# Attention outputs with the context rows stationary and the turned probabilities of two tiles moving, and row scales broadcast through DRAM

## The edit

The output matmul swaps its sides: a 128 x 128 chunk of the context rows is stationary, and the turned probabilities of two tiles move as 256 columns, so the result stands already as channel by row and is not transposed. The turned probabilities of a pair lie beside each other, in two pair buffers in place of three tile buffers. A pair's 24 high-part matmuls are issued in its even step, its 12 low-part ones in its odd step; a pair that straddles two batches is multiplied in two runs of 128 columns. The row scale is now a scale of columns and must stand on all partitions: the reciprocals of a pair (128 x 2) are written to DRAM, read back broadcast over the 128 partitions, and VectorE multiplies the pair in PSUM in place. The slot's bank now changes from pair to pair. Waits of the weight loads behind the loop follow.

```diff
-        W1 = sb("W1", [P, E, FF0])
-        W2 = sb("W2", [P, E, FF0 // P, C])
+        W = sb("W1_W2_turned", [P, 2 * E * FF0 + KC * P])
+        W1 = W[:, 0:E * FF0].rearrange("p (e f) -> p e f", e=E)
+        W2 = W[:, E * FF0:2 * E * FF0].rearrange("p (e k c) -> p e k c", e=E, c=C)
...
-        o_n = sb("outputs_scaled", [P, 4, C])
+        rden_all = sb("reciprocals_on_all_partitions", [P, 2, 2 * P])
...
                      (third[:, NK + 4:NK + 4 + HALF_ROW].bitcast(BF16), third[:, NK + 4 + HALF_ROW:NK + 4 + 2 * HALF_ROW].bitcast(BF16)))
-        turned = [v.bitcast(BF16).rearrange("p (a c r) -> p a c r", a=2, r=P) for v in
-                  (W1_flat[:, 2048:2048 + 2 * HALF_ROW], W2_flat[:, 0:2 * HALF_ROW], W2_flat[:, 2 * HALF_ROW:4 * HALF_ROW])]
+        turned_pair = [W[:, first:first + 2 * step].bitcast(BF16).rearrange("p (t x) -> p t x", t=2)[:, :, 0:2 * KC * P].rearrange(
+            "p t (a c r) -> p t a c r", a=2, r=P) for first, step in ((E * FF0 // 2, E * FF0 // 2), (2 * E * FF0 - KC * P, KC * P))]
+
+        def turned(tau, a):
+
+            return turned_pair[tau // 2 % 2][:, tau % 2, a]
 
         tmp, earlier, hid = (work[:, TOK * k:TOK * (k + 1)] for k in range(3))
...
+        rden_dram = nc.dram_tensor("reciprocal_rows", [PAIRS, P, 2], F32, kind="Internal").ap()
...
-        SLOT, TURNED = 6, 7
-
-        def outputs_of(tau):
-
-            return bank(6 + tau % 2, C)
+        def slot_bank(slot, n=512, p=P):
+
+            return bank(6 + (slot + 1) % 2, n, p)
+
+        def slot_of(kind, k):
+            return SLOT_OF[kind, k]
 
         def scores_of(tau):
...
+            def reciprocals_in(p):
+
+                sp.wait_ge(sem("rows_out"), 16 * (p + 2))
+                if p >= 2:
+                    sp.wait_ge(sem("o_scaled"), p - 1)
+                sp.dma_start(rden_all[:, p % 2], rden_dram[p].rearrange("r t -> (r t)").unsqueeze(0).broadcast_to([P, 2 * P])
+                             ).then_inc(sem(f"rden_in{p % 2}"), 16)
+
             for tau in range(TILES):
 
                 sp.wait_ge(sem("p_hi"), tau + 1)
-                if tau >= RING:
-                    sp.wait_ge(sem("pv_mm"), tau - RING + 1)
-                sp.dma_start_transpose(turned[tau % RING][:, 0], prob_rows[tau % RING][0]).then_inc(sem(f"turned_hi{tau % RING}"), 16)
+                if tau >= TURNS:
+                    sp.wait_ge(sem("pv_mm"), tau - TURNS + 1)
+                sp.dma_start_transpose(turned(tau, 0), prob_rows[tau % RING][0]).then_inc(sem(f"turned_hi{tau % TURNS}"), 16)
+                if tau % 2 == 0 and tau:
+                    reciprocals_in(tau // 2 - 1)
+                if tau % 2:
+                    sp.wait_ge(sem("rden"), tau + 1)
+                    sp.dma_start(rden_dram[tau // 2], rden[:, (tau - 1) % 8:(tau - 1) % 8 + 2]).then_inc(sem("rows_out"), 16)
                 sp.wait_ge(sem("p_lo"), tau + 1)
-                sp.dma_start_transpose(turned[tau % RING][:, 1], prob_rows[tau % RING][1]).then_inc(sem(f"turned_lo{tau % RING}"), 16)
+                sp.dma_start_transpose(turned(tau, 1), prob_rows[tau % RING][1]).then_inc(sem(f"turned_lo{tau % TURNS}"), 16)
...
-            def outputs(tau):
-
-                b, t = divmod(tau, BT)
-                if t == 0:
-                    pe.wait_ge(sem("cx_lo"), LOWS * (b + 1))
-                if tau >= 2:
-                    pe.wait_ge(sem("pv_out"), tau - 1)
-                if tau >= 3 and tau % 2:
-                    pe.wait_ge(sem("o_lo"), tau // 2)
-                if tau == 0:
-                    pe.wait_ge(sem("q_lo"), FIRST + H)
-                    pe.wait_ge(sem("rcol"), 1)
-                if tau % 2 == 0 and tau // 2 - 1 in SLOTS:
-
-                    kind, k = SLOTS[tau // 2 - 1]
-                    name, ahead = RELEASED_BY[kind]
-                    pe.wait_ge(sem(name), k + ahead)
-                v = turned[tau % RING]
-                for a, ready in enumerate(("turned_hi", "turned_lo")):
-                    pe.wait_ge(sem(f"{ready}{tau % RING}"), 16 * (tau // RING + 1))
+            def outputs(p, a):
+
+                if a == 0:
+                    pe.wait_ge(sem("cx_lo"), LOWS * ((2 * p + 1) // BT + 1))
+                    if p >= 2:
+                        pe.wait_ge(sem("o_lo"), p - 1)
+                    if p == 0:
+                        pe.wait_ge(sem("q_lo"), FIRST + H)
+                        pe.wait_ge(sem("rcol"), 1)
+                    if p - 1 in SLOTS:
+
+                        kind, k = SLOTS[p - 1]
+                        name, ahead = RELEASED_BY[kind]
+                        pe.wait_ge(sem(name), k + ahead)
+                for tau in (2 * p, 2 * p + 1):
+                    pe.wait_ge(sem(f"{('turned_hi', 'turned_lo')[a]}{tau % TURNS}"), 16 * (tau // TURNS + 1))
+                one_batch = 2 * p // BT == (2 * p + 1) // BT
+                for tiles in ((0, 2),) if one_batch else ((0, 1), (1, 2)):
+                    b = (2 * p + tiles[0]) // BT
+                    dst = bank(6 + p % 2, 2 * P)[:, P * tiles[0]:P * tiles[1]].rearrange("c (t r) -> c t r", r=P)
                     for c in range(KC):
                         n = LAST_KEYS if c == KC - 1 else P
                         for low in range(2 - a):
-                            last = pe.matmul(outputs_of(tau), v[0:n, a, c, :], cx_part(b % 2, low, slice(C * c, C * (c + 1)))[0:n],
-                                             start=a + c + low == 0, stop=a == 1 and c == KC - 1, skip_group_check=True)
-                last.then_inc(sem("pv_mm"), 1)
-
-            def transpose_outputs(p):
-
-                pe.wait_ge(sem("pv_out"), 2 * p + 2)
-                if p:
-                    pe.wait_ge(sem("o_lo"), p)
-                for tau in (2 * p, 2 * p + 1):
-                    last = pe.transpose(bank(TURNED)[:, P * (tau % 2):P * (tau % 2 + 1)], o_n[:, tau % 4, :], ident[:, :])
-                last.then_inc(sem("oT"), 1)
+                            last = pe.matmul(dst, cx_part(b % 2, low, slice(C * c, C * (c + 1)))[0:n],
+                                             turned_pair[p % 2][0:n, tiles[0]:tiles[1], a, c],
+                                             start=a + c + low + tiles[0] == 0, stop=a == 1 and c == KC - 1, skip_group_check=True)
+                if a:
+                    last.then_inc(sem("pv_mm"), 2)
...
-                pe.wait_ge(sem("pv_out"), 2 * slot + 1)
+                if slot:
+                    pe.wait_ge(sem("o_lo"), slot)
...
-                if g >= 2 and g % 2 == 0:
-                    transpose_outputs(g // 2 - 1)
                 for k in REST_AT.get(g, ()):
                     fold_query(k)
                 if g >= 0:
-                    outputs(g)
+                    outputs(g // 2, g % 2)
...
             def outputs_high(p):
 
-                act.wait_ge(sem("oT"), p + 1)
-                act.activation(qo[:, 0, 2 * P * p:2 * P * (p + 1)], bank(TURNED, 2 * P), ACT.Copy).then_inc(sem("o_hi"), 1)
+                act.wait_ge(sem("o_scaled"), p + 1)
+                act.activation(qo[:, 0, 2 * P * p:2 * P * (p + 1)], bank(6 + p % 2, 2 * P), ACT.Copy).then_inc(sem("o_hi"), 1)
...
-            def scale_outputs(tau):
-
-                dve.wait_ge(sem("pv_mm"), tau + 1)
-                dve.wait_ge(sem("rden"), tau + 1)
-                if tau >= 4:
-                    dve.wait_ge(sem("oT"), tau // 2 - 1)
-                dve.tensor_scalar(o_n[:, tau % 4, :], outputs_of(tau), rden[:, tau % 8:tau % 8 + 1], None, ALU.mult
-                                  ).then_inc(sem("pv_out"), 1)
+            def scale_outputs(p):
+
+                dve.wait_ge(sem("pv_mm"), 2 * p + 2)
+                dve.wait_ge(sem(f"rden_in{p % 2}"), 16 * (p // 2 + 1))
+                outputs = bank(6 + p % 2, 2 * P)
+                dve.tensor_tensor(outputs.rearrange("c (t r) -> c t r", t=2), outputs.rearrange("c (t r) -> c t r", t=2),
+                                  rden_all[:, p % 2].rearrange("c (r t) -> c t r", t=2), ALU.mult).then_inc(sem("o_scaled"), 1)
 
...
-                minus(qo[:, 1, part], bank(TURNED, 2 * P), qo[:, 0, part]).then_inc(sem("o_lo"), 1)
+                minus(qo[:, 1, part], bank(6 + p % 2, 2 * P), qo[:, 0, part]).then_inc(sem("o_lo"), 1)
...
-                if g >= 1:
-                    scale_outputs(g - 1)
+                if g >= 2 and g % 2 == 0:
+                    scale_outputs(g // 2 - 1)
                 tau = g + LEAD - 2
                 if 0 <= tau < TILES:
                     now = slice(tau % 8, tau % 8 + 1)
                     dve.wait_ge(sem("exp_f"), tau + 1)
+                    if tau >= 8:
+                        dve.wait_ge(sem("rows_out"), 16 * (tau // 2 - 2))
                     dve.reciprocal(rden[:, now], sums[:, now]).then_inc(sem("rden"), 1)
```

More of the change, by code:

```diff
@@ L43 @@
 RING = 3
+TURNS = 4
 LAST_KEYS = NK - (KC - 1) * P
@@ L63 @@
          42: ("project", 2), 49: ("project", 3), 50: ("mean", 1), 51: ("var", 1), 53: ("router", 1)}
```

(60 more changed lines are left out.)

8 lines of the change are left out of this document (4 added, 4 removed).

## The computation

```python
def _L0_xattn_ref(Q, K, V, Wq, bq, Wk, bk, Wv, bv, Wo, bo):   # Q: layernorm(x); K = V = ctx (16, 1500, 128)
    q = _split_heads(Q @ Wq + bq, NUM_HEADS, QK_LEN)          # 16 heads of 64
    k = _split_heads(K @ Wk + bk, NUM_HEADS, QK_LEN)
    v = _split_heads(V @ Wv + bv, NUM_HEADS, V_LEN)
    scores = jnp.einsum('bhqd,bhkd->bhqk', q, k) * scale
    attn = jax.nn.softmax(scores, axis=-1)
    out = jnp.einsum('bhqk,bhkd->bhqd', attn, v)
    out = out.transpose(0, 2, 1, 3).reshape(Q.shape[0], Q.shape[1], NUM_HEADS * V_LEN)
    return out @ Wo + bo

x = x + jnp.tanh(g_xattn[0]) * _L0_xattn_ref(_layernorm(x), ctx_1024, ctx_1024, ...)
x = x + jnp.tanh(g_ffn[0]) * _L0_ffn_ref(_layernorm(x), ...)
x = x + jnp.tanh(g_xattn[1]) * _L1_xattn_ref(_layernorm(x), ctx_1024, ctx_1024, mask, ...)
x = x + jnp.tanh(g_ffn[1]) * _L1_ffn_ref(_layernorm(x), ...)
```

## Baseline

| what | before |
|---|---|
| median of 3 runs (lowest to highest) | 717.36 us (712.0 to 773.47) |
| span of the profiled execution, slowest core | 703.6 us |
| spans of all cores in it | 694.9 to 703.6 us |
| mean granted TensorE clock of the slowest core | 0.966 |
| busy: TensorE matmul, VectorE, ScalarE, GpSimd | 649.2, 460.1, 477.7, 504.8 us |
| TensorE busy from 110 to 160 us, 260 to 310 us, 460 to 510 us | 50.00, 49.72, 50.00 us of 50 |
| packets of the queue of the transposes, 100 to 560 us | 102.1% of 16 engines' time |
| minus_maxima on VectorE, one | 0.27 us |
| a piece (one third of a batch) of low context rows on GpSimd | 1.07 us |

### One profiled run, no edit

How to read it: one execution, slowest core, us unless ns; L and a number is a source line. 1 busy time by engine, 2 the same in 40 slices (tenths; PEclk the granted TensorE clock), 3 DMA queues, 4 the chain that set the end, 5 groups by cost and what they waited for, 6 DMA issues and landing times.

```text
span 703.6 us, 16919 instructions; the slowest of 8 cores (694.9 to 703.6 us)
## 1 busy us (share of the span) xinstructions
PE 649.2 (92%) x6787; PEld 489.6 (70%) x6787; DVE 460.1 (65%) x896; ACT 477.7 (68%) x642; POOL 504.8 (72%) x333
## 2 busy tenths in 40 slices
PE   5898899999999999999998999999999778599977
PEld 4456677777767687777766676877776758477877
DVE  4687666666656655656679565565678668689743
ACT  3597577777767675775977677577768686555541
POOL 6479589898888877996898798699977232358700
PEclk9999899999999999999999999999999899679988
DMA  8579799999999999999999999999999843500000
GB/s 250 167 157 173 165 216 241 222 189 243 209 238 220 216 194 219 213 239 216 199 237 238 248 226 232 196 262 249 200 194 222 185 129 76 208 3 1 2 1 4
DMA packets 370349, 128.43 MB, mean 183 GB/s; under 512 B 354416, under 2 KB 360672, under 8 KB 369888
## 3 DMA queue, kind: packets, MB, share of 16 engines
q1 hardware_dynamic: 358176, 105.59, 81.0%
q10 hardware_dynamic: 12096, 21.77, 11.4%
HBM read 36.82 MB, written 0.11 MB: 52 GB/s over the span
## 4 chain that ended last, share of the span: by engine, by line
PE 55%; issue 12%; DVE 11%; POOL 9%; DMA 9%; ACT 4%; POOLq 0%; SPq 0%; DVEq 0%; ACTq 0%
PE ps L725 17%; PE ps L584 7%; PE ps L586 7%; PE ps L585 7%; DMA W<-third_probabilities 3%; DVE tile_score_maxima L1418 3%; DMA W<-work 3%; PE ps L932 3%; POOL work L548 3%; POOL W L548 2%; PE ps L971 2%; PE ps L910 2%; POOL third_probabilities L548 2%; POOL context_T_low L505 1%; PE ps L1011 1%
## 5 line engine op out<-in xcount | busy, mean ns | idle before, releaser
L1418 DVE TENSOR_REDUCE tile_score_maxima<-ps 128x1 f32<-128x1500 f32 x112 | 192.5, 1719 | 146.2 <-PE ps L586 146.2
L725 PE MATMUL ps<-context_rows,W 128*128 128x128 bf16 (+1 forms) x2688 | 253.6, 221 | 6.3 <-DMA W<-work 3.2
L725 PEld LDWEIGHTS ps<-context_rows,W 128*128 128x128 bf16 (+1 forms) x2688 | 212.8, 97 | 13.6 <-DMA W<-work 3.8
L725 PE MATMUL ps<-context_rows_low,W 128*128 128x128 bf16 x1344 | 167.2, 219 | 0.0
L1083 ACT ACTIVATE work<-ps,minus_maxima 128x1500 f32<-128x1500 f32 x75 | 113.3, 1510 | 67.8 <-DVE minus_maxima L1425 67.8
L548 POOL TENSOR_TENSOR work<-work 128x1500 bf16<-128x1500 f32 x38 | 116.1, 3056 | 38.3 <-ACT work L1093 30.9
L548 POOL TENSOR_TENSOR third_probabilities<-third_probabilities 128x1500 bf16<-128x1500 f32 x37 | 112.6, 3042 | 35.2 <-ACT third_probabilities L1093 31.9
L725 PEld LDWEIGHTS ps<-context_rows_low,W 128*128 128x128 bf16 x1344 | 131.2, 98 | 6.4 <-issue 1.6
L584 PE MATMUL ps<-context_T,queries_outputs 128*128 128x500 bf16 x336 | 128.7, 383 | 1.8 <-DVE rcol L1482 1.6
L586 PE MATMUL ps<-context_T,queries_outputs 128*128 128x500 bf16 x336 | 128.6, 383 | 0.0
L548 POOL TENSOR_TENSOR W<-work,x_rows 128x1500 bf16<-128x1500 f32 x37 | 112.7, 3046 | 20.5 <-ACT x_rows L1093 19.7
(11 more groups left out here) (286 smaller groups left out, 970.4 us busy)
## 6 DMA issues: line engine op xcount, KB each, us to landing
context_rows<-in_ctx_rows ACTq DMA_DIRECT2D x42, 256.0 KB, 4.2
context_T<-in_ctx_T ACTq DMA_DIRECT2D x42, 250.0 KB, 4.5
W<-in_W SPq DMA_DIRECT2D x3, 768.0 KB, 5.2
M_N_split<-in_V SPq DMA_DIRECT2D x1, 2048.0 KB, 8.6
context_rows<-in_ctx_rows SPq DMA_DIRECT2D x6, 256.0 KB, 7.4
context_T<-in_ctx_T SPq DMA_DIRECT2D x6, 250.0 KB, 7.2
queries_outputs<-M_N_split SPq DMA_DIRECT2D x32, 46.9 KB, 2.1
W<-in_W SPq DMA_DIRECT2D x5, 256.0 KB, 4.0
```

The costliest lines, as they stand in the source:

```text
L725: last = pe.matmul(outputs_of(tau), v[0:n, a, c, :], cx_part(b % 2, low, slice(C * c, C * (c + 1)))[0:n], start=a + c + low == 0, stop=a = ...
L1418: dve.tensor_reduce(m_raw[:, tau % 4:tau % 4 + 1], scores_of(tau), mybir.AxisListType.XY, ALU.max, negate=True).then_inc(sem("m_raw"), 1)
```

## Measured

The edit cost 67.2% of the run time.

| | before | after |
|---|---|---|
| median of 5 runs each (lowest to highest), us | 717.36 (706.98 to 773.47) | 1183.24 (1178.86 to 1191.69) |
| ratio after / before, 95% interval | | 1.672 (1.664 to 1.681) |
| span of the profiled execution, slowest core, us | 703.6 | 1177.1 |
| mean granted TensorE clock of that core | 0.966 | 0.808 |

The kernel became 67% slower. The ratio leaves out executions that a slower state of the chip lengthened, such as the one of 773.47 us, so it isn't the quotient of the two medians. The page of the kernel after, slowest core: the busy times, the slices of TensorE, of its granted clock and of the DMA engines, the packets of the transposes' queue, and the chain that ended last.

The account below looks back on a forecast made before the run. It took TensorE as setting the pace in the loop, nearly always fed, with other engines close behind. Its sum was 717.4 - 18 (removed work) + 12 (straddling pairs) + 3 (jitter) = 714 us, range 696 to 736.

Parts of the forecast that it names:

- the price of the two added DMAs: On the transposes' queue: two small DMAs added per pair, with no term of their own in the sum.
- 3 us of jitter: In the loop: jitter of the transposes costs another 3 us in the sum.
- the strongest way to the other side: Transposes, delayed by added DMAs, land 1 us past the 0.8 us slack in most pairs: 0.7 us a pair, 740 us.
- Removed work: On TensorE: no output transposes (0.22 us a pair) and 256-column matmuls (0.11 us) save 0.33 us a pair, 18 us.
- Pairs that straddle two batches: Eight pairs need the next batch's low context rows one tile earlier; 1.5 us on each, 12 us.
- The earlier need of the turned high parts: A pair's first half needs its second tile's turned high part: about 10.4 us against 11.2 of other TensorE work; just fits.

## Review

### Why the prediction was wrong

**The main cause.** The change writes the reciprocals of a pair of tiles to DRAM as 128 packets of 8 bytes side by side in 1 KB, and reads that 1 KB back at once in 128 packets, one for each partition. This round trip costs 8.4 us a pair: the changed kernel took 1183 us and, with the round trip left out, 712.8 us, and (1183.2 - 712.8) / 56 = 8.4. Put into the old kernel, with nothing using it, the round trip alone took that one from 711 to 1180 us. In steps, from the changed kernel without it:

| what is issued per pair | us | step |
|---|---|---|
| nothing | 712.8 | |
| write, nobody on the queue waits | 825.4 | +113 |
| the queue waits until it has landed | 859.2 | +34 |
| broadcast read, of one place of an input never written | 863.4 | +4 |
| broadcast read of the place just written (the change) | 1183.2 | +320 |
| for comparison, no read, no wait: the same 8-byte packets written 512 bytes apart | 716.5 | |
| for comparison, no read, no wait: 512-byte packets written to rows of their own | 716.3 | |

Each row is one run, except the change itself (a median of five), and the step of +4 is below what the old kernel varied between sets (6 us). The steps hold in this order only: alone, without write and wait, the broadcast from an input costs 38 us (751.0). So two things cost, and both are about one small place in DRAM that many packets share: writing it with many small packets (113 us, 109 of them gone when only the addresses move apart), and reading it right after (320 us, gone when the same read takes a place in an input). The transfers themselves are small. What they do is stall the DMA engines for microseconds: after a write the core moved 1 to 17 GB/s for 7 us, while two transposes between SBUF tiles were issued and had not landed, and a transpose landed 9.4 us after its issue (median) instead of 5.4. Since both kernels live on 224 such transposes, everything waits for them.

**The step that failed: the price of the two added DMAs.** The prediction counted them as "two small DMAs a pair on the queue of the transposes", with no term of their own in the sum beside 3 us of jitter, and, as the strongest way to the other side, 0.7 us a pair and 740 us. It had the right direction there (transposes landing late for TensorE) and was short by a factor of twelve: 8.4 us a pair. Small they are, 1 KB and 128 KB, but their price is not that of their size. No row of the kernel before held such a DMA inside the loop, and the page showed the DMA engines busy in every slice, so this was the term to bound widely. The range of 696 to 736 us had no room for it, nor even for the 740 us.

**The other terms.** They can be judged from the kernel with pair matmuls and without the round trip, 712.8 us against 711.0 before, where the sum, which had no term for the trip, had 714 against 717.4.
- Removed work, forecast 18 us: TensorE was busy for 632.2 us of its program instead of 649.2, 17.0 us less. The 256-column matmuls and the missing transposes do save what the rows said.
- Pairs that straddle two batches, forecast 8 x 1.5 = 12 us: the trace has the matmuls wait for the next batch's low context rows at six of the eight pairs, 6.8 us together. (At the first, 2.3 us pass for which the profile names no cause; at one there is no wait.) The mechanism was there, the size too high.
- The earlier need of the turned high parts, forecast to "just fit" with 3 us of jitter: this was too low. Waits for turned probabilities rose from 5 to 25 us in the loop. A slack of 0.8 us, worked out with a median landing time of 5.4 us, doesn't cover the late landings (3.3 to 9.0 us before). The three longest waits, 4.7 to 4.8 us each, stand where the second tile's high part landed 9.9, 7.6 and 10.1 us after its issue.
- Not forecast: TensorE's waits for scaled outputs, 8.2 us in the kernel before, are gone with the transposes of the outputs.

The sum forecast 3 us less and the measurement is 2 us more, which looks close, but that is luck: jitter was short by 17 us, the straddling pairs too dear by 5, and 8 us fell away unforecast.

**TensorE's clock came on top.** With idle gaps of up to 15 us in front of the matmuls, the granted clock fell to 0.80 on average over the loop (0.99 before), and from 511 to 518 us, behind 6.3 us without a matmul, to 0.57, near the lower level of 1.2 GHz (the loop, the stretch, and the chain of waits in it):

```profile
110.00:990.00 880.00, 531.21 (x3202) 338.93 (x3203) 277.15 (x457) 336.76 (x370) 382.40 (x182) 0.80 1.12 122
...
511.00:518.00 7.00, 6.64 (x30) 4.20 (x31) 0.00 (x0) 1.45 (x1) 0.99 (x1) 0.57 1.44 48
...
511.36 5.28 PE ps L748 x24
```

There a pair's 24 high-part matmuls took 5.28 us, 220 ns each, close to 256 columns at 1.2 GHz (213 ns). This is a consequence of the stalls: without the round trip the clock was 0.98. It is not quite absent there either: behind one of the waits of 4.8 us it was 0.58 for 4.9 us, and the 24 matmuls, which otherwise start within 2.5 us, took 4.5. How much of the 470 us the clock adds wasn't measured apart. TensorE was busy for 742.3 us with the round trip and 632.2 without, so an estimate from these two is at most 110 us.

**Small, or sharing a place.** The Trainium skill, "DMA: Bandwidth & Descriptors", section "Specifications", puts the smallest transfer for line rate at 512 bytes and says that below it the engine does a read-modify-write. Being below that size cost no more by itself here than not being below it: 8 bytes in places 512 bytes apart took 716.5 us, 512 bytes each 716.3. What was dear is small writes that share a place. Whether that sharing works through such a read-modify-write of overlapping stretches no run here shows.

**What stays open.** The mechanism in DRAM or in the engines behind the shared place; whether the read is dear because its place was just written, which is the nearest reading, or in part because it takes another place of a scratch tensor each time, where the cheap read took the same 1 KB of an input 56 times; why reading 128 distinct input rows cost 77 us beside the write (935.9 against 859.2); and whether a round trip through a layout with packets 512 bytes apart, which would need another form of read, keeps the cost away. That last one wasn't tried.

### What to carry to other kernels

Price a DMA by where its packets fall, not by its bytes: 128 packets of 8 bytes into one 1 KB place of DRAM cost 2 us a time here, reading that place back at once another 5.7, and the same packets 512 bytes apart next to nothing (716.5 us against 712.8 without any). When a change puts a DMA into the queue that feeds the kernel, look first for a row with that shape of DMA, and if there is none, measure it alone in the old kernel: the 1180 us of the old kernel with the round trip gave the size of the loss in one run. A slack worked out from median landing times is eaten by the tail: compare it with the longest landings.

### What the runs showed that was not expected

- The 8-byte packets lasted 9 to 10 ns each in the records and still cost 113 us of kernel time, as other packets stalled after them (up to 5 us for 256 bytes); a packet's own duration doesn't tell its price.
- A DMA engine can count as busy while it moves almost nothing: DMA share 1.12 in the loop at 122 GB/s after, 1.19 at 221 GB/s before. The GB/s line shows a stall, the busy line doesn't.
- 128 packets reading one never-written 1 KB of an input took 80 ns each on average, less than the 118 ns of the 2 KB packets of the same run; those that read a place right after small writes to it took 354 ns.
